# Bank jobs at each chunk's last place, and a depthwise convolution in nine whole-image taps

### What does this kernel compute?

```python
def attention(x, qkv_w, proj_w, pe_w):
    b, c, h, w = x.shape
    n = h * w
    qkv = conv1x1(x, qkv_w).reshape(b, NUM_HEADS, 2 * KEY_DIM + HEAD_DIM, n)
    q, k, v = jnp.split(qkv, [KEY_DIM, 2 * KEY_DIM], axis=2)
    attn = jax.nn.softmax(jnp.einsum('bhdn,bhdm->bhnm', q, k) * SCALE, axis=-1)
    out = jnp.einsum('bhdj,bhij->bhdi', v, attn).reshape(b, c, h, w)
    out = out + dwconv3x3(v.reshape(b, c, h, w), pe_w)
    return conv1x1(out, proj_w)
...
for i in range(N_BLOCKS):                       # 3 layers
    bf = bf + attention(bf, qkv_w[i], proj_w[i], pe_w[i])
    bf = bf + fmffn(bf, fc1_w[i], fc1_b[i], cw[i], fc2_w[i], fc2_b[i])
```

### Which lines change?

The convolution of an image is done in nine taps over all 32 rows, at places 14, 18, ..., 46 of the step, in place of nine for each half of the rows. `finish` keeps only the product with the normalisation; the addition to the convolution's result is a function of its own, at place 50 for the first half and right behind `finish` for the second. The semaphore `norm_step` is split by half, and `att_step` counts the additions. The jobs "qk" and "proj", "v" and "vt" of even steps, and "fc1" of even steps move to other places, mostly to place 3 of a chunk.

```diff
-CONV_AT = [[14 + 2 * t for t in range(9)], [1 + 2 * t for t in range(9)]]
+CONV_AT = [14 + 4 * t for t in range(9)]
+ADD_FIRST_AT = 50
 DONE_AT = 1
 SPLIT_AT, INVERT_AT = 23, 25
 
-QK_AT = [(0, 0), (1, 1)]
-PROJ_AT = [(2, 2), (3, 0)]
+QK_AT = [[(0, 3), (3, 3)], [(0, 3), (2, 3)]]
+PROJ_AT = [[(1, 3), (2, 3)], [(1, 3), (2, 1)]]
 ROWS_AT, INV_AT = [(6, 1), (14, 1)], [(6, 3), (14, 3)]
 
-V_AT = [[(12, 2), (12, 2)], [(12, 2), (13, 2)]]
-V_T_AT = [[(13, 0), (13, 2)], [(15, 0), (15, 2)]]
+V_AT = [[(12, 2), (12, 3)], [(12, 2), (13, 2)]]
+V_T_AT = [[(13, 1), (13, 3)], [(15, 0), (15, 2)]]
 
-FC1_AT = [[(7, 1), (7, 2), (9, 0), (9, 2), (11, 3), (12, 0)],
+FC1_AT = [[(5, 1), (5, 3), (7, 3), (8, 3), (10, 3), (11, 3)],
           [(7, 0), (7, 1), (10, 0), (10, 3), (11, 0), (11, 2)]]
...
             def finish(j, hf):
 
                 at, half = slice(HALF * hf, HALF * hf + HALF), 2 * j + hf
-                flat = att[:].rearrange("p a b -> p (a b)")
                 dve.wait_ge(pv_done, NT * (half + 1))
                 dve.wait_ge(norm_in[hf], 16 * HEADS * (j + 1))
-                nc.vector.tensor_tensor(norm[:, at], pv_ps[:], norm[:, at], ALU.mult).then_inc(norm_step, 1)
-                dve.wait_ge(norm_step, 2 * half + 1)
-
-                dve.wait_ge(conv_taps, 9 * half + 9)
-                nc.vector.tensor_tensor(flat[:, at], flat[:, at], norm[:, at], ALU.add).then_inc(norm_step, 1)
+                nc.vector.tensor_tensor(norm[:, at], pv_ps[:], norm[:, at], ALU.mult).then_inc(norm_step[hf], 1)
+
+            def add_finished(j, hf):
+
+                at = slice(HALF * hf, HALF * hf + HALF)
+                flat = att[:].rearrange("p a b -> p (a b)")
+                dve.wait_ge(norm_step[hf], j + 1)
+                dve.wait_ge(conv_taps, 9 * j + 9)
+                nc.vector.tensor_tensor(flat[:, at], flat[:, at], norm[:, at], ALU.add).then_inc(att_step, 2)
...
-            def conv(j, hf, n):
-
-                (dy, dx), rows = offsets[n], SIDE // 2
+            def conv(j, n):
+
+                dy, dx = offsets[n]
                 (r0, r1), (c0, c1) = rect(dy), rect(dx)
-                r0, r1 = max(r0, rows * hf), min(r1, rows * hf + rows)
...
                         if m == 0 and h == DONE_AT and (attn if hf else post):
                             finish(j, 0) if hf else finish(j - 1, 1)
+                            if not hf:
+                                add_finished(j - 1, 1)
+                        if attn and HEADS * c + h == ADD_FIRST_AT:
+                            add_finished(j, 0)
...
-                        if attn and place in CONV_AT[hf]:
-                            conv(j, hf, CONV_AT[hf].index(place))
+                        if attn and HEADS * c + h in CONV_AT:
+                            conv(j, CONV_AT.index(HEADS * c + h))
```

More of the change, by code:

```diff
@@ L729, in bank_jobs @@
         if early:
-            add("qk", n, QK_AT[n])
+            add("qk", n, QK_AT[s][n])
         if prep:
@@ L735, in bank_jobs @@
         if post:
-            add("proj", n, PROJ_AT[n])
+            add("proj", n, PROJ_AT[s][n])
         if prep if n else attn:
@@ L828, in layers @@
     pv_done = sem(st, "pv_done")
-    norm_step = sem(st, "norm_step")
+    norm_step = [sem(st, f"norm_step{h}") for h in range(2)]
+    att_step = sem(st, "att_step")
     conv_taps = sem(st, "conv_taps")
@@ L930, in spread @@
                 sp.wait_ge(inv_out, 16 * half + 16)
-                wait_from(sp, norm_step, 2 * half - 2)
+                wait_from(sp, att_step, 2 * half - 2)
                 for h in range(HEADS):
@@ L967, in _ @@
                 item(first, 0)
-                wait_from(sp, conv_taps, 18 * first)
+                wait_from(sp, conv_taps, 9 * first)
                 sp.dma_start(w_pe[:], io["L1_conv_pe_w"][layer]).then_inc(pe_w_in, 16)
@@ L1306, in conv @@
                 else:
-                    dve.wait_ge(conv_taps, 18 * j + (9 * hf + n))
+                    dve.wait_ge(conv_taps, 9 * j + n)
                     nc.vector.scalar_tensor_tensor(dst, src, w, dst, ALU.mult, ALU.add).then_inc(conv_taps, 1)
@@ L1317, in read_out @@
                 if kind == "v" and n == 0:
-                    wait_from(dve, conv_taps, 18 * (j + 1))
+                    wait_from(dve, conv_taps, 9 * (j + 1))
                 if kind == "rows":
@@ L1381, in step @@
                         before = divmod(HEADS * c + h - SPLIT_LAG, HEADS)
-                        if early and before in QK_AT:
-                            split(j, QK_AT.index(before), True)
-                        if attn and place in CONV_AT[hf]:
-                            conv(j, hf, CONV_AT[hf].index(place))
+                        if early and before in QK_AT[s]:
+                            split(j, QK_AT[s].index(before), True)
+                        if attn and HEADS * c + h in CONV_AT:
+                            conv(j, CONV_AT.index(HEADS * c + h))
             def leave(r, later):
@@ L1441, in job @@
                     pe.wait_ge(proj_w_in, 16 * (i // N_IMG) + 16)
-                    pe.wait_ge(norm_step, 4 * i + 4)
+                    pe.wait_ge(att_step, 4 * i + 4)
                     last = nc.tensor.matmul(bank[:], w_proj[:], att[:].rearrange("p a b -> p (a b)")[:, at],
@@ L1496, in values @@
                 if m == 0:
-                    wait_from(pe, norm_step, 4 * j + (2 * hf - 1))
+                    wait_from(pe, norm_step[1 - hf], j + hf)
                 pe.wait_ge(prob_ready, 64 * j + HEADS * (c + 1))
```

### What does the profiler show before the change?

How to read it: one execution, slowest core, us unless ns; L and a number is a source line. 1 busy time by engine, 2 the same in 40 slices (tenths; PEclk the granted TensorE clock), 3 DMA queues, 4 the chain that set the end, 5 groups by cost and what they waited for, 6 DMA issues and landing times.

```text
span 4967.4 us, 70526 instructions
## 1 busy us (share of the span) xinstructions
PE 4166.9 (84%) x17522; PEld 1490.6 (30%) x17522; DVE 3831.5 (77%) x4911; ACT 3729.6 (75%) x6655; POOL 2378.3 (48%) x3621
## 2 busy tenths in 40 slices
PE   3898788888888888888888888888888888888887
PEld 1333222332232233223223323322332332233234
DVE  7894387878878887887888788788878878888732
ACT  1221398888888888888888888888888888888842
POOL 6400005436544743754564374456437445643754
PEclk9897799999999999999999999999999999999988
DMA  5324323112121221222112121211312121121135
GB/s 207 144 110 174 92 48 68 30 26 44 27 46 26 35 38 25 48 52 46 27 33 40 24 46 27 40 33 27 71 26 46 27 36 36 25 46 27 21 141 202
DMA packets 128912, 283.50 MB, mean 57 GB/s; under 512 B 31088, under 2 KB 37744, under 8 KB 121712
## 3 DMA queue, kind: packets, MB, share of 16 engines
q1 hardware_dynamic: 128624, 280.95, 23.9%
HBM read 189.76 MB, written 91.10 MB: 57 GB/s over the span
## 4 chain that ended last, share of the span: by engine, by line
PE 31%; issue 22%; DVE 16%; ACT 11%; POOL 7%; DVEq 1%; ACTq 1%; DMA 0%; POOLq 0%; SPq 0%
PE bank L1469 8%; PE pv_ps L1501 7%; DVE neg_max L1270 6%; PE max_ps L1516 5%; ACT max_ps L1203 5%; PE s_ps L1487 4%; ACT prob L1193 4%; PE bank L1451 3%; DVE att L1308 3%; POOL z L1098 2%; POOL z L1046 2%; POOL tmp L1046 1%; ACT hid L1180 1%; DVE hid L1351 1%; POOL hid L1046 1%
## 5 line engine op out<-in xcount | busy, mean ns | idle before, releaser
L1270 DVE TENSOR_REDUCE neg_max<-max_ps 128x1 f32<-128x1024 f32 x1536 | 1865.1, 1217 | 518.0 <-PE max_ps L1516 466.9
L1193 ACT ACTIVATE prob<-s_ps 128x512 f32<-128x512 f32 x3072 | 1757.5, 613 | 539.8 <-PE s_ps L1487 523.7
L1203 ACT ACTIVATE max_ps<-max_ps,neg_max 128x1024 f32<-128x1024 f32 x1536 | 1698.0, 1105 | 81.0 <-DVE neg_max L1270 78.6
L1516 PE MATMUL max_ps<-k_st,q_st 96*128 96x512 bf16 x3072 | 955.2, 393 | 340.9 <-ACT max_ps L1203 320.6
L1487 PE MATMUL s_ps<-q_st,k_st 99*128 99x512 bf16 x3072 | 1173.0, 392 | 79.2 <-ACT prob L1193 59.0
L1501 PE MATMUL pv_ps<-prob,v_t 128*32 128x512 f32 x6144 | 865.6, 637 | 1.0 <-ACT prob L1193 1.0
L1098 POOL TENSOR_TENSOR z<-tmp 128x256 f32<-128x256 f32 x144 | 100.9, 726 | 1480.5 <-DVE tmp L1359 1478.6
L1487 PEld LDWEIGHTS s_ps<-q_st,k_st 99*128 99x128 bf16 x3072 | 298.8, 97 | 1114.7 <-ACT prob L1193 836.2
L1046 POOL TENSOR_TENSOR tmp<-hid 128x512 f32<-128x512 f32 (+1 forms) x288 | 332.6, 1208 | 588.5 <-ACT hid L1180 574.1
L1308 DVE SCALAR_TENSOR_TENSOR att<-v,w_pe,att 128x496 f32<-128x496 f32 (+3 forms) x768 | 593.4, 773 | 0.1
L1469 PE MATMUL bank<-z,w_fc 128*128 128x256 f32 (+3 forms) x2304 | 516.4, 359 | 46.8 <-DVE v L1336 24.8
(11 more groups left out here) (125 smaller groups left out, 3886.0 us busy)
## 6 DMA issues: line engine op xcount, KB each, us to landing
parts_scratch<-parts SPq DMA_DIRECT2D x48, 768.0 KB, 4.5
q_st<-parts_scratch SPq DMA_DIRECT2D x288, 128.0 KB, 6.8
k_st<-parts_scratch SPq DMA_DIRECT2D x288, 128.0 KB, 7.3
xa<-in_x SPq DMA_DIRECT2D x32, 1024.0 KB, 7.9
norm<-inv_scratch SPq DMA_DIRECT2D x384, 64.0 KB, 2.0
x_scratch<-xa SPq DMA_DIRECT2D x16, 1024.0 KB, 4.1
x<-x_scratch SPq DMA_DIRECT2D x12, 1024.0 KB, 5.6
fc_freq_scratch<-fc_f SPq DMA_DIRECT2D x3, 3072.0 KB, 9.8
```

The costliest lines, as they stand in the source:

```text
L1193: nc.scalar.activation(prob[c % 2][:, h, :], s_ps[i % 2][:], ACT.Exp).then_inc(prob_ready, 1)
L1203: nc.scalar.activation(max_ps[unit % 2][:], max_ps[unit % 2][:], ACT.Exp, bias=neg_max[:, odd, unit:unit + 1], accum_out=row_sum[:, odd, u ...
L1270: nc.vector.tensor_reduce(neg_max[:, odd, unit:unit + 1], max_ps[unit % 2][:], op=ALU.max, axis=AX.X, negate=True).then_inc(max_ready, 1)
L1516: last = nc.tensor.matmul(max_ps[unit % 2][:, keys], q_st[at][0:KQ, h, first:first + P], k_st[at][0:KQ, h, keys], start=True, stop=True)
```

### What were the times without the change?

| | before |
|---|---|
| the profiled execution's own time | 4969.18 us |
| its span | 4967.4 us |
| busy: PE, DVE, ACT, POOL | 4166.9, 3831.5, 3729.6, 2378.3 us |
| busy between 600 and 4700 us, of 4100 us | PE 3501.99, DVE 3323.82, ACT 3500.55, POOL 2101.23 us |
| mean granted TensorE clock, 600 to 4700 us | 0.96 |
| chain of waits that ended last, by engine | PE 31%, issue 22%, DVE 16%, ACT 11%, POOL 7% |
| taps of the convolution (`scalar_tensor_tensor`) | 768, 593.4 us |
| maxima of the units | 1536, 1865.1 us |

### Faster or slower?

Slower: a run takes 1.0% more time than it did.

The changed kernel took 5021.31 us (median of 4 runs, 5019.90 to 5024.56) against 4970.16 us before: a ratio of 1.0104, 95% interval 1.009 to 1.0118. It is slower by 51 us, outside the predicted range and on the other side.

What follows compares the result with a forecast made beforehand. In the attention steps no engine alone was the limit: TensorE, VectorE and ScalarE each about 85% busy. From 4970.16 us, 30 us of VectorE's saving and a little from moved jobs were to give 4937 us, range 4885 to 4985.

Steps and rivals of the forecast that it cites:

- Nine taps give back 35 to 105 us of VectorE: Convolution: nine whole-image taps replacing 18 half ones save 0.7 to 2.2 us an image, 35 to 105 us over 48 images.
- Somewhat under half of that, 30 us, lies on the path: Of VectorE's saved time only 30 us shortens the kernel, since outside the convolution's stretch VectorE waits for TensorE.
- the premise that ScalarE waits for the maximum behind a tap: In the convolution's stretch VectorE runs without gaps, and ScalarE waits for the maximum behind a tap; no size given.
- the sentence that a tap and then a bank's copy stand between two maxima: Convolution's stretch: a 1.2 us tap and a copy make nearly 3 us from maximum to maximum, then 1.2 us.
- Two buffers should just level the uneven gaps: Convolution's stretch: two buffers should just level gaps of nearly 3 us and 1.2 us between maxima.
- The moved bank jobs bring a little more: Jobs at a chunk's last place no longer hold up products that ScalarE's reads release; a little gain, no figure.
- The early fc1 jobs find their rows free: First hidden-layer jobs, about 8 us earlier, should not wait, as GpSimd had 15 us of rest before its next transform.
- The strongest way to the other side: ScalarE idles about 0.15 us more at nine taps, early jobs await GpSimd: 1 us an image, 5015 us; slower had 0.22.

### Why was the prediction wrong?

The main cause of the 51 us: in odd steps the whole-image taps were put just ahead of read-outs of the one PSUM bank that all small products share. Each holds the read-out up by some 0.5 us more than a half-image tap did, TensorE stands at its next job for that bank, and the scores queued behind the job reach ScalarE late: in chunks 6 to 12 of an odd step ScalarE waited 6.3 us for scores before and 9.8 us after, and for a maximum 0.2 us before and not at all after. The convolution's change alone made the kernel 101 us slower (ratio 1.0196); the whole change with only the odd steps' taps moved away from the read-outs took 4943.56 us, 78 us less than the changed kernel and 0.6% less than before. With the taps moved ScalarE's wait for scores in those chunks was 5.2 us. Length and number of the taps were the same as in the changed kernel, so it is where they stand that cost the time. In the balance of the whole change a turn of two steps in the repeated part takes 2.8 us more, half of it in the even step and half in the odd one; the odd step's 1.4 us are what is left after the moved jobs have given back 2.2 us there, and the even step's 1.4 us are about what the moved jobs alone cost it (1.6 us).

Point by point:

- *Nine taps give back 35 to 105 us of VectorE.* Right: it was busy 69.9 us less. With GpSimd idle, in the 21 repeated odd steps, a half tap took 0.717 us and a whole one 1.226 us by their means, 0.21 us given back for a pair; beside a busy GpSimd, in even steps, it was 0.94 and 1.43 us, 0.45 us given back.
- *Somewhat under half of that, 30 us, lies on the path.* This is the step that failed, with its sign. It took VectorE's work as a sum, and weighed only one customer of it, the maxima, by the premise that ScalarE waits for the maximum behind a tap. That premise did not hold even before: of ScalarE's waits 78.6 us were for maxima and 523.7 us for scores, and in chunks 3 to 12, where the taps stood, it waited 0.9 us for maxima and 14.5 us for scores in a pair of steps. Nor was VectorE as busy as the other two: 81% of the repeated part, where TensorE and ScalarE were at 85%. The other customer, the shared bank, was seen only in the sentence that a tap and then a bank's copy stand between two maxima, and there the copy was counted as a delay of the maximum, not as the delayed one. The trace after separates the two: ScalarE's wait for maxima fell to 47.6 us, and its wait for scores rose to 593.0 us.
- *Two buffers should just level the uneven gaps.* Borne out as far as ScalarE's wait for the maxima goes, which fell; little hung on it, as that wait was small.
- *The moved bank jobs bring a little more.* Right in sum: with the jobs moved alone the kernel took 4953.80 us, 0.27% less than before, and TensorE's waits for ScalarE's reads of the maxima's banks fell from 307.9 to 210.9 us in 4080 us. Missed: fc1's second job at place 3 of chunk 5 in even steps is read out behind a tap and four small operations, so that TensorE stands for 2.44 us ahead of the next bank job where it was 0.53 us (1.14 us with the jobs moved alone). Even steps lost 1.6 us by the moved jobs, odd steps gained 2.2 us. The same mechanism, then, but a side cause: with that job and a transpose one place earlier the whole change took 5003.41 us, by an interval that overlaps the changed kernel's.
- *The early fc1 jobs find their rows free.* Held, with one wait of 2.3 us in the whole repeated part, but by hardly a microsecond, not by 15: in the middle even step after, fc1's first read-out starts 25.1 us into the step, and GpSimd had passed to its second tile at 24.7 us. The 15 us of rest come behind its third tile and say nothing of the first. Putting the six jobs back changed nothing (5022.81 us).
- *The strongest way to the other side: ScalarE idle at each tap by uneven gaps, and a wait for GpSimd, 5015 us.* The time came out near that; that was luck, for the way was another: ScalarE's wait for maxima fell, VectorE's wait for GpSimd's rows was 2.3 us in all, and the same long taps at other places belonged to a kernel faster than before.
- *What wasn't thought of: the granted clock.* Chunk 7 of odd steps had two lengths after. The windows around chunks 6 and 7 show both (start and end, us, busy us of PE, PEld, DVE, ACT and POOL, granted clock, DMA share, GB/s); the first pair is a step in full clock, the second one with a drop to half, 1.2 GHz of 2.4, for 3.4 us.

```profile
2475.50:2482.50 7.00, 5.24 (x28) 2.02 (x26) 6.16 (x12) 5.28 (x11) 0.00 (x0) 1.00 0.01 2
2482.50:2489.50 7.00, 5.99 (x26) 2.18 (x25) 5.00 (x7) 4.35 (x9) 0.00 (x0) 1.00 0.12 40
1766.80:1772.80 6.00, 4.29 (x24) 1.68 (x22) 5.17 (x11) 4.28 (x10) 0.00 (x0) 1.00 0.01 2
1772.80:1781.40 8.60, 7.58 (x26) 2.52 (x25) 5.01 (x7) 4.36 (x9) 0.00 (x0) 0.80 0.10 33
```

The chunk took 7.0 us at a clock of 1.00 and 8.6 us at 0.80, with the same instructions. Such drops came in 12 of 21 odd steps after, behind TensorE's two waits of 1.0 us for the bank in chunks 6 and 7; before, with waits of 0.5 us, the chunk took 6.53 us and 2 of 21 had one; with the jobs moved alone, or with the taps moved away, none had. Chunks 6, 7, 10, 11 and 12 of odd steps lose 3.8 us by their means: some 3.0 us without any drop (0.5, 0.5, 0.3, 1.2 and 0.5 us), and the drop adds 1.6 us in 12 of 21 steps, 0.9 us by its mean. In this chunk it came in 12 of 21 odd steps or more in every kernel with the waits of 1.0 us, and in 2 or none with the shorter ones, so it is most likely a follower of the waits; its part was not tested by itself. Over the repeated part the fastest kernel, the one with the taps moved, had the lowest clock of all, 0.93, by drops in even steps.

The Trainium skill, "PSUM — Partial Sum Buffer", section "Engine vs sequencer instructions", says that VectorE's queue is strictly first in, first out, and that matmuls start and complete in program order. By this rule, a 0.27 us copy behind a 1.21 us tap waits for all of it, and the scores behind a bank job wait with it; the trace agrees (TensorE waited 1.01 us behind such a pair after, and not at all once the tap was moved). On the taps beside a busy GpSimd, "SBUF — State Buffer", section "Who interferes with whom" of the Trainium skill, says that VectorE and GpSimd share a pair of ports under a lock. The trace agrees in direction: 1.23 us for a whole-image tap with GpSimd idle and 1.43 us with it working.

What stays open: why the two parts of the change cost 51 us together, where they sum to 86 us alone (some 10 us of it is that chunk 7 of odd steps took 8.4 us by its mean with the convolution's change alone and 7.9 us in the whole change, by fewer drops of the clock); what decides whether the same two waits are followed by a drop, in 12 of 21 steps here and in 14, 16 and 18 of 21 in kernels whose bank jobs stood elsewhere; and how much of even steps' loss is the clock, whose mean there went from 0.94 to 0.89.

### What carries over to other kernels?

When work on an engine is merged into longer pieces, look first at what is queued behind each piece. Holding up a short copy that frees a shared buffer can cost more than the merging saves: put the long pieces behind such copies, not ahead of them, and read the effect from the producer's wait for the buffer, not from the busy share of the engine that became faster. And where a change has a part that saves work and a part that moves it, move the pieces alone before the form is blamed: with the same nine taps the kernel was 1.0% slower than before, and 0.6% faster once those of odd steps stood at other places.

### What did the runs show of the hardware?

Two waits of TensorE of 1.0 us each, some 4 us apart, were followed in 12 of 21 cases by 3.4 us at half clock, and in the other 9 by none. The drop lengthened the chunk by 1.6 us, more than the 1.0 us by which the two waits had grown. Yet the mean clock of the repeated part did not order the kernels: 0.97 before (4970 us), 0.94 after (5021 us), 0.95 with the jobs alone (4954 us), 0.93 with the taps moved (4944 us), 0.96 with the convolution's change alone (5070 us, the slowest). The small operations of 128x16 elements that split the maxima take 0.17 us each on VectorE beside an idle GpSimd; beside a busy one they took 0.65 to 0.70 us in the lines shown and 0.52 us by their mean.
